# Scores and P times V as 64-row by 32-column products, and y copied two banks by each engine

### Which function is being tuned?

```python
# x [64,128,512], s = cond [64,256]; B,N,F = 64,128,512; H = 16 heads of D = 32
def modulated_linear(x, s, aff_w, aff_b, w, b):
    style = s @ aff_w.T + aff_b
    w_mod = w[None, :, :] * style[:, None, :]
    demod = rsqrt(sum(w_mod * w_mod, axis=2) + EPS)
    return einsum('bni,boi->bno', x, w_mod * demod[:, :, None]) + b
# layer 0: attention over the heads of each token
kx = modulated_linear(x, s, k_aff_w, k_aff_b, k_w, k_b).reshape(B, N, H, D)
q = k = v = kx
scores = einsum('bnhd,bnjd->bnhj', q, k) / sqrt(D)
out = einsum('bnhj,bnjd->bnhd', softmax(scores), v).reshape(B, N, F)
x = x + modulated_linear(out, s, o_aff_w, o_aff_b, o_w, o_b)
# layer 1: a linear layer whose weight of rank K = 30 is decoded from s
U = (s @ W_dec + b_dec).reshape(B, 513, 30)
param = einsum('bik,kj->bij', U, V)
x = x + (einsum('bsd,bde->bse', x, param[:, :-1]) + param[:, -1][:, None, :])
```

### What does the change do?

A product over 128 rows and 128 moving columns becomes two, over rows 0 to 63 and 64 to 127, with 64 moving columns each (two samples). The two halves go into two different banks, so that a bank holds two samples of eight groups instead of four samples of four. The banks are filled, and waited for, in pairs. The moving view of P and the order in which ScalarE writes the result into `aq` follow. Beside that, y of each step is copied out with banks 0 and 1 by ScalarE and 2 and 3 by VectorE; before, ScalarE took one bank and VectorE three, but for the last two steps.

```diff
--- before.py
+++ after.py
@@ -99,12 +99,12 @@
         bds = k_diag.rearrange("p (c m) -> p c m", c=Q)
         bdp = p_diag.rearrange("p (c m) -> p c m", c=Q)
         bd_scores = k_diag.rearrange("p (q g c e) -> p q g c e", q=Q, g=GG, c=4)
-        bd_probs = p_diag.rearrange("p (c g q e) -> p c g q e", c=Q, g=GG, q=Q)
+        bd_probs = p_diag.rearrange("p (c G a g q e) -> p c G a g q e", c=Q, G=2, a=2, g=GG // 2, q=2)
         kn_v = kn.rearrange("p (q m n) -> p m q n", m=KT, q=Q)
 
         kq_v = kq.rearrange("p (h c n) -> p h c n", h=H, n=2)
         v_v = vt.rearrange("p (g q d) -> p g q d", g=GG, q=Q)
-        aq_v = aq.rearrange("p (h c n) -> p h c n", h=H, n=2)
+        aq_v = aq.rearrange("p (h g a c n) -> p a h g c n", h=H, g=GG, a=2, c=2)
         an_v = an.rearrange("p (q m n) -> p m q n", m=KT, q=Q)
         yb_v = yb.rearrange("p (q f) -> p q f", q=Q)
         xtok_v = xtok.rearrange("p (q f) -> p q f", q=Q)
@@ -251,16 +251,13 @@
 
             return w_bank(2 + n % 2) if n < CH else g_bank(n % 2)
 
-        def y_by_act(t):
-
-            return 2 if t >= T - 2 else 1
 
         def y_there(eng, t, b):
 
-            if b < y_by_act(t):
-                eng.wait_ge(act_y, max(t, 2 * t - T + 2) + 1 + b)
+            if b < 2:
+                eng.wait_ge(act_y, 2 * t + b + 1)
             else:
-                eng.wait_ge(dve_y, min(3 * t, 2 * t + T - 2) + b + 1 - y_by_act(t))
+                eng.wait_ge(dve_y, 2 * t + b - 1)
 
         def lo_there(eng, t, i):
 
@@ -636,19 +633,24 @@
                         pe.wait_ge(k_placed_pool, 32 * t)
                     else:
                         pe.wait_ge(k0_placed, 64)
-                    for j in range(4):
-                        if later(t):
-                            y_there(pe, t - 2, j)
-                        elif prev:
-                            pe.wait_ge(act_aq, 4 * (t - 1) + j + 1)
-                        else:
-                            pe.wait_ge(dve_u, 16)
-                        for g in range(4 * j, 4 * j + 4):
+                    for G in range(2):
+                        for j in (2 * G, 2 * G + 1):
+                            if later(t):
+                                y_there(pe, t - 2, j)
+                            elif prev:
+                                pe.wait_ge(act_aq, 4 * (t - 1) + j + 1)
+                            else:
+                                pe.wait_ge(dve_u, 16)
+                        for g in range(8):
                             for c in range(4):
-                                last = pe.matmul(g_bank(j)[32 * c:32 * (c + 1), (g % 4) * P:(g % 4 + 1) * P],
-                                                 kp[:, g, c, :], bd_scores[:, :, g, c, :],
-                                                 start=True, stop=True)
-                        last.then_inc(pe_s, 1)
+                                for h in range(2):
+                                    p = slice(64 * h, 64 * (h + 1))
+                                    last = pe.matmul(g_bank(2 * G + h)[32 * c:32 * (c + 1), 64 * g:64 * (g + 1)],
+                                                     kp[p, 8 * G + g, c, :],
+                                                     bd_scores[p, 2 * h:2 * (h + 1), 8 * G + g, c, :],
+                                                     start=True, stop=True)
+                                    if (g, c) == (7, 3):
+                                        last.then_inc(pe_s, 1)
 
                     for j in range(4):
                         if nxt:
@@ -743,15 +745,19 @@
                 if cur:
 
                     pe.wait_ge(act_v, 4 * (t + 1))
-                    for j in range(4):
-                        if j % 2 == 0:
-                            pe.wait_ge(dve_bp, 2 * t + j // 2 + 1)
-                            pe.wait_ge(act_bp, 2 * t + j // 2 + 1)
-                        for g in range(4 * j, 4 * j + 4):
+                    for G in range(2):
+                        pe.wait_ge(dve_bp, 2 * t + G + 1)
+                        pe.wait_ge(act_bp, 2 * t + G + 1)
+                        for g in range(8):
                             for q in range(Q):
-                                last = pe.matmul(g_bank(j)[32 * q:32 * (q + 1), (g % 4) * P:(g % 4 + 1) * P],
-                                                 v_v[:, g, q, :], bd_probs[:, :, g, q, :], start=True, stop=True)
-                        last.then_inc(pe_pv, 1)
+                                for h in range(2):
+                                    p = slice(64 * h, 64 * (h + 1))
+                                    last = pe.matmul(g_bank(2 * G + h)[32 * q:32 * (q + 1), 64 * g:64 * (g + 1)],
+                                                     v_v[p, 8 * G + g, q, :],
+                                                     bd_probs[p, 2 * h:2 * (h + 1), G, q // 2, g, q % 2, :],
+                                                     start=True, stop=True)
+                                    if (g, q) == (7, Q - 1):
+                                        last.then_inc(pe_pv, 1)
                 if not prev:
                     transpose_u(1, range(4, 8))
                 if t + 2 < T:
@@ -1022,7 +1028,7 @@
 
                     if n == t - 1 and cur:
                         act.wait_ge(dve_bp, 2 * (t + 1))
-                    for b in range(y_by_act(n)):
+                    for b in range(2):
                         act.wait_ge(pe_y, 4 * n + b + 1)
                         if n >= 1:
                             act.wait_ge(stored[b], 16 * n)
@@ -1074,9 +1080,10 @@
                     else:
                         act.wait_ge(pe_an, 4)
                     for j in range(4):
-                        act.wait_ge(pe_pv, 4 * t + j + 1)
-                        act.activation(aq_v[:, :, 16 * j:16 * (j + 1), :],
-                                       g_bank(j).rearrange("p (c h n) -> p h c n", c=16, h=H), ACT.Copy)\
+                        act.wait_ge(pe_pv, 4 * t + j // 2 * 2 + 2)
+                        g = 8 * (j // 2)
+                        act.activation(aq_v[:, j % 2, :, g:g + 8, :, :],
+                                       g_bank(j).rearrange("p (g c h n) -> p h g c n", g=8, c=2, h=H), ACT.Copy)\
                             .then_inc(act_aq, 1)
                 ahead = t + 2 < T
                 if ahead:
@@ -1236,7 +1243,7 @@
 
                 def row_maxima(j):
 
-                    dve.wait_ge(pe_s, 4 * t + j + 1)
+                    dve.wait_ge(pe_s, 4 * t + j // 2 * 2 + 2)
                     dve.tensor_reduce(rmax[:, 16 * j:16 * (j + 1)],
                                       g_bank(j).rearrange("p (a h n) -> p a n h", h=H, n=2), axis=AX.X, op=ALU.max)\
                         .then_inc(dve_max, 1)
@@ -1318,7 +1325,7 @@
 
                     if n == t - 1 and cur:
                         dve.wait_ge(act_bp, 2 * (t + 1))
-                    for b in range(y_by_act(n), Q):
+                    for b in range(2, Q):
                         dve.wait_ge(pe_y, 4 * n + b + 1)
                         if n >= 1:
                             dve.wait_ge(stored[b], 16 * n)
```

### Where does the old version spend its time?

The page is one execution under the profiler, slowest core; times in us unless marked ns, Lnnn a source line. Parts: engine busy times, 40 slices in busy tenths (PEclk is TensorE's granted clock), DMA queues, the critical chain, the costliest instruction groups (busy, mean ns, idle before and its releaser), DMA issues. The chain is left out here.

```text
span 692.1 us, 19213 instructions
## 1 busy us (share of the span) xinstructions
PE 660.1 (95%) x7678; PEld 548.9 (79%) x7678; DVE 543.7 (79%) x1245; ACT 494.6 (71%) x1163; POOL 158.9 (23%) x285
## 2 busy tenths in 40 slices
PE   6999989999999999999999999999999999999795
PEld 6767758788888888888888888888788888888673
DVE  0624959979797889979797979798898979796963
ACT  3854748868686878787796968686778778695650
POOL 6002013040504032222223040504122222212300
PEclk9999999999999999999999999999999999999998
DMA  8987976564644637282726363554628273716021
GB/s 240 366 264 202 260 214 161 171 176 137 173 150 132 190 89 234 62 254 68 211 86 180 117 176 135 160 162 126 196 64 250 69 200 108 204 31 181 2 74 65
DMA packets 72089, 109.69 MB, mean 158 GB/s; under 512 B 13492, under 2 KB 39172, under 8 KB 69952
## 3 DMA queue, kind: packets, MB, share of 16 engines
q1 hardware_dynamic: 62944, 84.45, 40.3%
q0 software_dynamic: 9056, 24.01, 13.3%
HBM read 40.26 MB, written 20.97 MB: 88 GB/s over the span
## 5 line engine op out<-in xcount | busy, mean ns | idle before, releaser
L424 POOL DMA_DIRECT2D arena<-arena x105 | 64.0, 617 | 344.2 <-DVE arena L1315 307.4
L724 PE MATMUL Wp<-hi,w_hi 128*128 128x512 f32 x256 | 100.6, 393 | 5.3 <-issue 2.4
L1231 DVE SCALAR_TENSOR_TENSOR lo<-Wp,par,hi 128x128 fp32r<-128x128 f32 x240 | 65.8, 343 | 48.6 <-ACT hi L928 48.6
L967 ACT ACTIVATE arena<-Wp,bias,par 128x128 f32<-128x128 f32 x240 | 88.0, 456 | 20.4 <-PE Wp L535 19.9
L724 PE MATMUL Wp<-lo,w_hi 128*128 128x512 f32 x256 | 100.4, 392 | 0.0
L724 PE MATMUL Wp<-hi,w_lo 128*128 128x512 f32 x256 | 100.1, 391 | 0.0
L535 PE MATMUL Wp<-hi,w_hi 128*128 128x512 f32 x240 | 95.1, 396 | 0.0
L535 PE MATMUL Wp<-hi,w_lo 128*128 128x512 f32 x240 | 93.5, 390 | 0.0
L535 PE MATMUL Wp<-lo,w_hi 128*128 128x512 f32 x240 | 93.5, 389 | 0.0
L1078 ACT ACTIVATE arena<-Gp 128x512 f32<-128x512 f32 x64 | 38.2, 597 | 68.5 <-PE Gp L752 68.5
L1249 DVE SCALAR_TENSOR_TENSOR lo<-arena,par,hi 128x128 fp32r<-128x128 f32 x248 | 69.5, 347 | 18.2 <-ACT hi L998 18.0
(11 more groups left out here) (131 smaller groups left out, 1136.2 us busy)
## 6 DMA issues: line engine op xcount, KB each, us to landing
arena<-in_x_dram SPq DMA_DIRECT2D x16, 1024.0 KB, 7.1
out_dram<-arena SPq DMA_DIRECT2D x62, 256.0 KB, 3.5
arena<-arena SPq DMA_DIRECT2D x247, 64.0 KB, 2.5
arena<-in_L_cond_W_dec_dram SPq DMA_DIRECT2D x64, 240.0 KB, 5.6
arena<-arena POOLq DMA_DIRECT2D x217, 64.0 KB, 2.7
arena<-kp POOLq DMA_DIRECT2D x34, 256.0 KB, 5.4
arena<-kp SPq DMA_DIRECT2D x30, 256.0 KB, 4.0
u_scratch<-arena SPq DMA_DIRECT2D x4, 1024.0 KB, 7.2
```

What stands on the lines that cost most here:

```text
L424: pool.dma_start(group(kq, q, k), group(kn, k, q)).then_inc(k_moved_pool, 16)
L724: last = pe.matmul(w_bank(m), a[1][:, i, m * P:(m + 1) * P], b[:, i, :], start=(i == 0 and n == 0), stop=(i == KT - 1 and n == 2))
L967: last = act.activation(kn_v[:, m, q, :], w_bank(m)[:, q * N:(q + 1) * N], ACT.Identity, bias=bias[:, 0, m:m + 1], scale=factor(t + 1, DK, ...
L1231: last = dve.scalar_tensor_tensor(out=lo[:, i, c], in0=w_bank(i)[:, c], scalar=factor(n, SK, i, q), in1=hi[:, i, c].bitcast(f32), op0=ALU. ...
```

### How fast was the old version?

| | |
|---|---|
| profiled execution, its own time | 693.9 us |
| its span in the trace | 692.1 us |
| TensorE (PE) busy | 660.1 us, 95% |
| weight loads (PEld) busy | 548.9 us, 79% |
| VectorE (DVE) busy | 543.7 us, 79% |
| ScalarE (ACT) busy | 494.6 us, 71% |
| GpSimd (POOL) busy | 158.9 us, 23% |
| granted TensorE clock | 0.995 of full |

### What was expected?

TensorE was taken as the bound. Gains of 1.2 us at P times V and 0.3 at scores over 16 steps gave 24 us, cut to 21 for the first and last steps: 691.8 - 21 = 671 us, range 657 to 700.

### What happened to the run time?

New time over old: 1.186, so slower.

The changed kernel takes 822.74 us (median of four runs, 817.3 to 830.17) against 692.28 us (690.77 to 693.69): 1.186 times the time before, with a 95% interval of 1.178 to 1.194. It is 130 us slower, far outside of the range of the forecast. The interval rests on the three of the four runs that agree within 1%; the fourth, 830.17 us, ran at a lower granted clock (0.916, where the others had 0.925 to 0.932).

What follows compares the result with a forecast made beforehand.

Steps and rivals of the forecast that it cites:

- That TensorE bounds the kernel, at 660 of 692 us busy: Whole kernel: TensorE was taken as the bound, 660 of 692 us busy.
- That eight tiles work at once and streaming gets cheaper: Scores and P times V: halved rows and columns let eight tiles run at once, 1.7 us a stage instead of 3.4.
- The forecast of 2.0 to 2.4 us: Time allowed for each scores or P times V stage, a gain of 1.0 to 1.4 us per stage.
- that a stage may be priced by its pace once it runs: Both stages: if streaming sets the pace, 256 x 107/2/8 = 1.7 us; 2.0 to 2.4 us allowed.
- the 13 to 14 ns at which nothing is won: Milder slow case: at this pace a record, stages stay as long and ScalarE's extra copy makes the kernel 697 us.
- That ScalarE's further copy of y holds the scores back by some 0.5 us a step: Before the scores: ScalarE copies two banks of y, 0.60 us more, so scores may start at 413.42 instead of 412.96.
- That nearly all of the gain at P times V reaches the end: After P times V, work mostly follows TensorE's order, so its gain of about 1.2 us a step counts nearly whole.
- The other side: Both stages: small records no faster than 27 ns, 6.9 us a stage, about 800 us; chance of slower overall 0.26.
- the forecast of 671: Whole kernel: predicted time in us, 691.8 - 21, with chance of faster 0.68.

### Why was the prediction wrong?

The main cause: the change sends TensorE 8,192 more loads and matmuls, and the engine then runs out of instructions in and behind the two stages that are densest in them. In the changed kernel's trace TensorE stands for 106.3 us in 41 gaps that each end 1.15 to 1.59 us after a packet of 256 instructions landed; the kernel before has none. With the records doubled and nothing else changed (columns split, all 128 rows, old banks and copies) the kernel took 799.96 us against 693.05: 107 of the 130 us. With every product and row half of the change but bfloat16 operands, which make one record of each two (and also halve the stages' own time), it took 689.08 us, and the waits on issue before the two stages fell from 92.3 to 16.5 us.

Point by point:

- **That TensorE bounds the kernel, at 660 of 692 us busy: right, and still true.** It is why nothing else could absorb the gaps: TensorE's idle time grew from 692.1 - 660.1 = 32.0 to 818.6 - 676.0 = 142.6 us, 110.6 us more, and its busy time by 15.9. These two make the 126.5 us between the profiled spans.

- **That eight tiles work at once and streaming gets cheaper: right.** The stages' busy time fell from 118.8 to 102.6 us, and an uninterrupted run of 250 matmuls took 2.71 us, (2.71 - 0.23) / 249 = 10 ns apart, for 27 ns before. Whole, a stage would take about 2.8 us instead of 3.7. The forecast of 2.0 to 2.4 us was somewhat too low; it went by a burst of 32 loads at 5 ns each. bfloat16 products of the same shape came 8 to 9 ns apart; what sets this pace is open.

- **The step that failed: that a stage may be priced by its pace once it runs, from 6.7 ns a matmul (1.7 us for 256) to the 13 to 14 ns at which nothing is won.** The supply of instructions was no term of the sum. It is the term that was left out, and it measured 106.3 us of standing still. The page before had its row: 61 packets with 1.00 MB on the instruction queue. The changed kernel has 93, one for each 256 further instructions. Where TensorE starves, the next 256 come after 4.66 us at the quickest (from 483.81 to 488.47 us of its trace) and 5.66 at the slowest of five such places, so 127 matmuls at 37 ns or more. Before, the 128 matmuls and loads of a stage lasted 3.7 us, less than that; but this is one block, and most other matmuls of a step take 80 to 230 ns each. So the old kernel probably ran near the edge in just these stages, and its trace shows no gap from it. The changed one wants 512 instructions within 2.8 us.

- **That long products between the stages help: only so far.** Two projections of some 22 us stand ahead of P times V, and use 192 loads and matmuls. After them TensorE ran 250 matmuls, then stood for 2.49 us. With the 127 matmuls ahead of them that makes three blocks from one gap to the next. Blocks don't pile up over a long, slow stretch: while the projections ran, from 491.8 to 513.7 us, only two packets came, at 491.80 and 509.08 us, and about two blocks are at hand behind them. The Trainium skill, on its page "Runtime: NRT & Kernel Launch", section "Instruction fetch mechanics", says that instructions are refilled in 16 KiB blocks of 256 and that crossing a boundary is mostly hidden. The first the trace bears out, with 16 KB to a packet; the second holds for the kernel before and fails here by 1.5 to 5.0 us at 41 boundaries. The section also gives TensorE a store of 2,048 instructions; no run here shows it, and the 754 from gap to gap after 22 us of slow work would do with less.

- **The clock was no term either.** Behind the gaps it is granted at 0.50 in places (1.2 GHz), with a mean of 0.932 for 0.995; the trace has it at 0.50 for 114.1 us in all, for 9.4 before. The busy time of TensorE outside of the two stages rose by 15.9 + 16.2 = 32 us though its work there is the same, 20 of them at the turning of V right behind the scores (31.9 us before, 52.0 after; in one step 3.21 for 1.97). So of 126.5 us, 110.6 is standing still, 32 is put down to the slower clock, and 16 is given back by faster stages. In the kernel with the columns split the clock kept 0.969 and the rest of TensorE lost only 31.4 - 19.9 = 11.5 us (its stages were 138.7 us busy, 19.9 more). This is why the full change is slower than that one although its array work is less. Its stages are busy 36.1 us less and TensorE stands 35.9 us more, which cancels: instructions that are used up faster only make the gaps longer. What remains is the other work, 20.6 us longer at the lower clock, and that is the 20.4 us between the two spans.

- **That ScalarE's further copy of y holds the scores back by some 0.5 us a step: right as a wait, and no cost alone.** In one step of the changed kernel TensorE waits 0.72 us for ScalarE before the scores, for 0.23 before, and 9.3 us in all, for 2.8. But alone, in the kernel before, the new share of the copies made 693.14 us against 693.05, ratio 0.9998 (0.9969 to 1.0028).

- **That nearly all of the gain at P times V reaches the end: untested.** In the changed kernel the gaps swallow it, and no run had the full array work with enough instructions.

- **The other side was named, with about 800 us, for the wrong reason.** It assumed an even 27 ns for every small product. The trace shows 10 ns in bursts with gaps of 1.5 to 5 us between them. That 800 lies near the measured 822.74 is luck.

- **What the change could win with enough instructions** isn't shown. With half of the products left out, so that the records are as many as before, the kernel took 684.74 us (674.44 to 690.0) against 693.05, with 7.1 us of waits on issue and a new wait of 14.1 us for the DMA that places K. Half of the array work is gone there too, and still no run reached the forecast of 671.

### What carries over to other kernels?

When a change splits matmuls, count instructions before cycles: 256 a block here, 4.7 to 5.7 us to the next one once the engine starved, and each float32 product of these stages costs two loads and two matmuls. A stage of 128 load-and-matmul pairs in 3.7 us between slower ones showed no such gap; stages of 256 pairs, whether at 10 or at 14 ns a pair, did in this kernel, and so, in a few steps, did stages of 128 pairs in 1.3 to 2.1 us. The tiling that doubled the records lost more than it saved. In a profile the sign is idle time put down to "issue" in a stage without semaphores, with the same number of matmuls, or a multiple of it, between one gap and the next, whatever they compute. The trace's times of the instruction packets then settle it.

### What was not expected of the hardware?

- A starved TensorE got its next 256 instructions after 4.66 us in one step of the changed kernel, 4.84 us with the columns split (from 479.33 to 484.17), and 3.84 us with nearly 2 MB a step less moved beside it. Only about 1 us of it is the packet on its way (0.95, 0.95 and 1.19 us); 2.46, 2.44 and 1.25 us pass before it starts, and 1.25, 1.46 and 1.41 us from its landing to the first matmul.
- Small tiles in float32 ran 10 ns apart as 64 rows by 32 columns by 64, and 14.2 ns apart over 128 rows: splitting the columns alone costs little in the array, 3.85 us for 256 where 128 of twice the width took 3.70.
- In the changed kernel the clock fell to 0.50 behind a gap of 2.54 us, within the burst that followed it, and in the one with split columns it stayed at 1.00 through gaps of 2.01 and 2.80 us (window, length; busy us and count of PE, PEld, DVE, ACT, POOL; clock, DMA share, GB/s):

```profile
480.00:482.00 2.00, 1.37 (x98) 1.21 (x87) 1.20 (x2) 0.00 (x0) 0.00 (x0) 1.00 1.05 276
482.00:484.00 2.00, 0.00 (x0) 0.00 (x0) 0.00 (x0) 0.00 (x0) 0.00 (x0) 1.00 0.92 322
```
